# Reordering the start, the drain and the two layer norms of an 8-core mixer and feed-forward kernel

## What was changed

An activation on one element (table_set) loads the function table of ScalarE at chosen places: Exp before the parameters have landed, Silu ahead of turn 0, Sqrt at turn 31, Silu after the middle norm, Sqrt at the last feed-forward tile. POOL's copy of hm waits for dt instead of the low halves. The decays (on PE and ACT) stand before turn 0. Weight conversions move to other places in the turns. In the drain, DVE's order of scan, low_y and dt_hidden changes, and POOL's last weight subtraction (take_low(34)) moves in front of its last sum of squares. PE's products of the last tiles are split by token tile. Both layer norms interleave their two tiles in another order, and ACT finishes the first tile. There are fewer filler products.

```diff
@@ L146 @@
             def __init__(self, name):
-                self.st, self.mv = sb(name + "st", [P, CP, 6]), sb(name + "mv", [P, CP, 2])
+                self.st, self.mv, self.off = sb(name + "st", [P, CP, 6]), sb(name + "mv", [P, CP, 2]), sb(name + "off", [P, 1])
                 self.var, self.root, self.inv, self.sum, self.rs = [sb(name + n, [P, CP]) for n in ("var", "root", "inv", "sum", "rs")]
-                self.s = sems(name, "x st mv var root inv sum rs out")
+                self.s = sems(name, "x st mv var root inv sum rs off out0 out1")
+                self.done = [self.s["out0"], self.s["out1"]]
@@ L242 @@
+        def table_set(func):
+            nc.scalar.activation(warm[:], eps[:], func)
         def layer_norm_roots(act, x):
...
                 nc.scalar.activation(x.root[:, cp:cp + 1], x.mv[:, cp, 1:2], ACT.Sqrt, bias=eps[:], scale=0.25).then_inc(x.s["root"], 1)
+        def normalize_first(act, x):
+            act.wait_ge(x.s["rs"], 1)
+            act.wait_ge(x.s["off"], 1)
+            nc.scalar.activation(acc[:, 0, :], acc[:, 0, :], ACT.Identity, bias=x.off[:], scale=x.rs[:, 0:1]).then_inc(x.done[0], 1)
@@ L346 @@
+            act.wait_ge(c["eps"], 1)
+            table_set(ACT.Exp)
             act.wait_ge(t["par"], 16)
@@ L383 @@
                                      bias=bpar[:, i, 4:5], scale=bpar[:, i, 3:4]).then_inc(b["cv0"], 1)
+                if i == 0:
+                    act.wait_ge(g["a"], 1)
+                    nc.scalar.activation(val["ea"][:], val["a"][:], ACT.Exp, scale=-1.0).then_inc(g["ea"], 1)
@@ L393 @@
-            def silu_set():
-                act.wait_ge(c["eps"], 1)
-                nc.scalar.activation(warm[:], eps[:], ACT.Silu)
             def cells():
@@ L422 @@
+            decays()
+            table_set(ACT.Silu)
+            take_high(3)
             for k in range(NJ + LAG + 1):
...
                     residual()
-                if k == 0:
-                    act.wait_ge(g["a"], 1)
-                    nc.scalar.activation(val["ea"][:], val["a"][:], ACT.Exp, scale=-1.0).then_inc(g["ea"], 1)
                 if k < NJ:
...
                                          bias=par[:, k, 4:5], scale=par[:, k, 3:4]).then_inc(s["cv0"], 1)
-                if k == 0:
-                    decays()
-                    silu_set()
-                    take_high(3)
-                if LAG <= k < NJ - 1:
+                if LAG <= k < NJ + 1:
                     take_out_high(k + 3)
@@ L449 @@
                     if k < LAG:
+                        take_high(k + 4)
                         take_out_high(k + 3)
...
                     nc.scalar.activation(hs[:, k % RING, :], cv[:, k % 2].rearrange("p s l -> p (s l)"), ACT.Silu).then_inc(s["hs"], 1)
+                if k == NJ - 1:
+                    table_set(ACT.Sqrt)
                 if 0 <= u < NJ:
...
                     square(u)
-                if k < NJ - 2:
+                if LAG <= k < NJ:
                     take_high(k + 4)
             act.wait_ge(n["pv"], 1)
-            act.wait_ge(c["eps"], 1)
             for to, func, name in ((rms.root, ACT.Sqrt, "root"), (rms.var, ACT.Identity, "var")):
                 nc.scalar.activation(to[:], pv[:, :, 0], func, bias=eps[:], scale=0.25 / INTER).then_inc(rms.s[name], CP)
-            for i in (NJ + 2, NJ + 3):
-                take_high(i)
-                take_out_high(i)
             layer_norm_roots(act, mid)
+            normalize_first(act, mid)
             for cp in range(CP):
...
                 nc.scalar.activation(fhi[:, :, tile_cols(cp)], bank[:, cp, :].rearrange("p (k t) -> p k t", k=KE), ACT.Copy).then_inc(n["hi"], 1)
+            table_set(ACT.Silu)
@@ L480 @@
                     nc.scalar.activation(sg[:, m % 2, :], pgate[m % 2][:, 0:TOK], ACT.Silu).then_inc(f["sg"], 1)
+                if m == NM - 1:
+                    table_set(ACT.Sqrt)
                 i = m + 1 + NJ + 2
@@ L493 @@
             layer_norm_roots(act, last)
+            normalize_first(act, last)
@@ L644 @@
                 turn(part)
-            for part in range(len(PARTS)):
-                low_part(part)
+            low_part(0)
+            low_part(1)
             dve.wait_ge(c["par"], 16)
@@ L665 @@
             stt(v["un"], v["xb"], -1.0, v["xb"], ALU.mult, ALU.min).then_inc(g["un"], 1)
+            low_part(2)
             dve.wait_ge(g["ex"], 1)
@@ L722 @@
                 if LATE <= u < NJ - 1:
-                    dt_hidden(u + 1)
-                if LATE <= u < NJ - 1:
                     scan(u + 1)
-                if LATE <= u - 1 < NJ:
+                if u == LATE:
+                    low_y(u - 1)
+                if u == NJ:
                     low_y(u - 1)
@@ L751 @@
+                    if u == LATE - 1:
+                        scan(u + 1)
+                    if LATE < u < NJ:
+                        low_y(u - 1)
+                    if LATE <= u < NJ - 1:
+                        dt_hidden(u + 1)
                     if 1 <= u <= LATE:
@@ L761 @@
                     tt(y_of(u), y_of(u), sg[:, u % RING, :], ALU.mult).then_inc(s["y"], 1)
+                if u + 1 == 0:
+                    scan(0)
                 if k <= NJ:
                     take_out_low(k + 1)
-                if 0 <= u + 1 <= LATE:
+                if 0 < u + 1 < LATE:
                     scan(u + 1)
-                if 0 <= u < LATE:
+                if 0 <= u < LATE - 1:
                     low_y(u)
@@ L797 @@
-                def finish(cp):
-                    dve.wait_ge(x.s["rs"], cp + 1)
-                    ts(acc[:, cp, :], acc[:, cp, :], x.mv[:, cp, 0:1], x.rs[:, cp:cp + 1], ALU.subtract, ALU.mult).then_inc(x.s["out"], 1)
+                def offset():
+                    dve.wait_ge(x.s["rs"], 1)
+                    ts(x.off[:], x.mv[:, 0, 0:1], x.rs[:, 0:1], -1.0, ALU.mult, ALU.mult).then_inc(x.s["off"], 1)
+                def finish():
+                    dve.wait_ge(x.s["rs"], 2)
+                    ts(acc[:, 1, :], acc[:, 1, :], x.mv[:, 1, 0:1], x.rs[:, 1:2], ALU.subtract, ALU.mult).then_inc(x.done[1], 1)
...
                 stats(0)
+                moments(0)
                 total(1)
-                moments(0)
                 stats(1)
+                moments(1)
                 variance(0)
                 invert(x, 0)
-                moments(1)
+                variance(1)
                 newton(x, 0)
-                variance(1)
+                invert(x, 1)
                 scale(x, 0)
-                finish(0)
-                invert(x, 1)
                 newton(x, 1)
+                offset()
                 scale(x, 1)
-                finish(1)
+                finish()
@@ L847 @@
             def ffn_sum(cp):
-                dve.wait_ge(f["po"], NM + cp)
-                dve.wait_ge(mid.s["out"], cp + 1)
+                dve.wait_ge(f["po"], NM - 1 + cp)
+                dve.wait_ge(mid.done[cp], 1)
                 tt(acc[:, cp, :], acc[:, cp, :], po[cp], ALU.add).then_inc(last.s["x"], 1)
@@ L893 @@
-            pool.wait_ge(t["lo"], len(PARTS))
+            pool.wait_ge(g["dt"], 1)
             nc.gpsimd.tensor_copy(hm[:].rearrange("p k (s t) -> p k s t", s=NB), X2[:, 0:CHUNK].rearrange("p t k s -> p k s t")).then_inc(n["hm"], 1)
@@ L913 @@
                     take_low(k + 3)
-            take_low(NJ + 2)
+                if k == NJ + 1:
+                    take_low(NJ + 2)
             for m in range(NM):
@@ L1108 @@
                         pe.wait_ge(b["conv"], 6)
-                    out_products(o, 0)
-                    if o == NJ - 1:
+                    if o < NJ - 1:
+                        out_products(o, 0)
+                        pe.wait_ge(s["ylo"], o + 1)
+                        out_products(o, 1).then_inc(s["po"], 1)
+                    else:
+                        out_products(o, 0, tiles=[0])
                         pe.wait_ge(s["sq"], NJ)
                         squares(sq[:, o % 2], False).then_inc(n["pv"], 1)
-                    pe.wait_ge(s["ylo"], o + 1)
-                    out_products(o, 1).then_inc(s["po"], 1)
+                        out_products(o, 0, tiles=[1])
+                        pe.wait_ge(s["ylo"], o + 1)
+                        out_products(o, 1).then_inc(s["po"], 1)
...
             pe.wait_ge(rms.s["rs"], CP)
-            hold_clock(4, 2)
+            hold_clock(3, 2)
             for cp in range(CP):
                 pe.wait_ge(mid.s["x"], cp + 1)
-                hold_clock(6 + 3 * cp, 2)
+                hold_clock(5 + 2 * cp, 2)
             for cp in range(CP):
-                pe.wait_ge(mid.s["out"], cp + 1)
+                pe.wait_ge(mid.done[cp], 1)
                 for kk in range(KE):
...
                 mm.then_inc(n["B"], 1)
-                hold_clock(3 + 2 * cp, 2)
+                hold_clock(1 + 2 * cp, 2)
@@ L1151 @@
                         pe.wait_ge(mid.s["x"], CP)
-                    if u < NM - 1:
+                    if u < NM - 2:
```

(19 more changed lines are left out.)

## The program it belongs to

```python
h = _L0_tok_ref(x, ...)          # per token t: K = 2*Re(Ct @ exp(log(dA) * l)), 64 inputs -> 512 values
# mixer
proj = h @ W_in.T                # gate (4096), hidden (4096) + B, C (256), dt (64)
h_BC = silu(causal_conv4(proj[hidden, B, C]))
dt = clip(softplus(dt + dt_bias), 0);  At = -exp(A_log) * dt
Hdt = hidden * dt
M = (C @ B.T per chunk of 64) * exp(segsum(At))
Yd = M @ Hdt;  Yoff = C @ (states of the same chunk) * exp(cumsum(At))
y = Yd + Yoff + D * hidden
yf = y * silu(gate)
mix = (norm_w * yf * rsqrt(mean(yf*yf) + eps)) @ W_out.T
h = layernorm(h + mix)
# feed-forward
h = layernorm(h + (silu(h @ w_gate.T) * (h @ w_up.T)) @ w_down.T)
```

## Baseline

| | |
|---|---|
| time, median of 3 runs | 311.64 us (311.25 to 311.82) |
| the profiled execution's own time, and its span on the slowest core | 311.02 us, 309.5 us |
| spans of the 8 cores | 308.8 to 309.5 us |
| granted TensorE clock, mean of each core | 0.985 to 0.995 |
| busy: PE / DVE / ACT / POOL | 86% / 70% / 54% / 58% |
| chain that ended last: PE / DVE / issue / ACT | 70% / 15% / 8% / 4% |
| weight conversion to whi (ACT, L330), x49, mean | 1.058 us |
| weight subtraction to wlo (POOL, L863), x49, mean | 2.506 us |
| Newton step (DVE, L780) of the middle norm's second tile | 0.22 us |
| product that first follows a weight subtraction in the chain, after which the chain stays on PE for long / root of the mean square | 68.06 us / 222.06 us |
| last normalized tile written / end of the span | 307.08 us / 309.5 us |

### Profiler output for the unedited kernel

One profiled execution on the slowest core, in us unless ns is written; L12 is line 12 of the kernel. 1 busy time (PEld: TensorE's weight loads), 2 busy tenths in 40 slices (PEclk: granted clock), 3 DMA queues, 4 the chain that ended last, 5 costly groups with the idle time before them and its releaser, 6 DMA issues.

```text
span 309.5 us, 8500 instructions; the slowest of 8 cores (308.8 to 309.5 us)
## 1 busy us (share of the span) xinstructions
PE 267.3 (86%) x2497; PEld 240.0 (78%) x2497; DVE 218.1 (70%) x569; ACT 168.4 (54%) x357; POOL 178.5 (58%) x143
## 2 busy tenths in 40 slices
PE   0048789879999999999999999996789999999980
PEld 0048678768888888898888898984689899999970
DVE  2998589698889898988898989898484322333224
ACT  1330448867676767675767575742534554445312
POOL 0589826436565656565656556563141988888710
PEclk9999999999999999999999999999999999999997
DMA  6891025988749456476495535455100855300001
GB/s 125 267 334 50 4 102 117 212 296 161 216 125 237 153 201 172 174 184 193 114 204 182 184 118 191 121 191 160 43 3 16 295 202 204 104 0 3 0 1 68
DMA packets 10252, 44.32 MB, mean 143 GB/s; under 512 B 1760, under 2 KB 2656, under 8 KB 10208
## 3 DMA queue, kind: packets, MB, share of 16 engines
q1 hardware_dynamic: 10208, 43.79, 48.2%
HBM read 43.19 MB, written 0.59 MB: 141 GB/s over the span
## 4 chain that ended last, share of the span: by engine, by line
PE 70%; DVE 15%; issue 8%; ACT 4%; POOL 1%; DMA 1%; DVEq 1%; ACTq 0%; POOLq 0%
PE bank L204 40%; PE bank L1042 21%; PE bank L1093 3%; DVE bank L257 2%; PE bank L1048 2%; DVE cv L694 2%; DMA tok_par<-in_tokpar 1%; PE bank L990 1%; DVE tok_T L262 1%; POOL wlo L863 1%; DVE tok_T L256 1%; ACT whi L330 1%; DVE v_un L667 1%; DVE bank L751 1%; PE bank L935 1%
## 5 line engine op out<-in xcount | busy, mean ns | idle before, releaser
L863 POOL TENSOR_TENSOR wlo<-stage,whi 128x1024 fp32r<-128x1024 f32 x49 | 122.7, 2506 | 14.6 <-ACT whi L330 14.6
L204 PE MATMUL bank<-hhi,whi 128*128 128x268 f32 (+1 forms) x260 | 77.7, 299 | 1.1 <-POOL wlo L863 0.6
L204 PE MATMUL bank<-hhi,wlo 128*128 128x268 f32 (+1 forms) x260 | 74.2, 285 | 0.0
L204 PE MATMUL bank<-hlo,whi 128*128 128x268 f32 (+1 forms) x260 | 74.0, 285 | 0.0
L1042 PE MATMUL bank<-wohi,ys 128*128 128x512 f32 x192 | 70.7, 411 | 1.4 <-ACT ys L459 1.1
L908 POOL TENSOR_TENSOR M<-Z,G 128x256 f32<-128x256 f32 x32 | 23.5, 735 | 68.0 <-DVE Z L702 64.9
L330 ACT ACTIVATE whi<-stage 128x1024 fp32r<-128x1024 f32 x49 | 51.8, 1058 | 8.4 <-DMA stage<-in_w_mix 4.5
L694 DVE SCALAR_TENSOR_TENSOR cv<-bank,par,cv 128x256 f32<-128x256 f32 x96 | 46.4, 483 | 13.1 <-ACT cv L435 4.4
L204 PEld LDWEIGHTS bank<-hhi,whi 128*128 128x128 f32 x260 | 48.8, 188 | 7.4 <-issue 6.7
L204 PEld LDWEIGHTS bank<-hlo,whi 128*128 128x128 f32 x260 | 49.0, 189 | 0.1
L204 PEld LDWEIGHTS bank<-hhi,wlo 128*128 128x128 f32 x260 | 48.8, 188 | 0.0
(11 more groups left out here) (179 smaller groups left out, 482.1 us busy)
## 6 DMA issues: line engine op xcount, KB each, us to landing
stage<-in_w_mix SPq DMA_DIRECT2D x32, 768.0 KB, 6.0
stage<-in_w_ffn SPq DMA_DIRECT2D x16, 768.0 KB, 4.9
DEC<-decay SPq DMA_DIRECT2D x16, 256.0 KB, 7.5
stage<-in_w_bc SPq DMA_DIRECT2D x1, 512.0 KB, 6.7
out<-acc SPq DMA_DIRECT2D x2, 256.0 KB, 2.1
tok_x<-in_x SPq DMA_DIRECT2D x1, 136.0 KB, 3.6
par<-in_par SPq DMA_DIRECT2D x1, 128.0 KB, 6.8
w_dt<-in_w_dt SPq DMA_DIRECT2D x1, 128.0 KB, 5.6
```

The source lines that it names most:

```text
L204: mm = nc.tensor.matmul(outs, wx[i % WSLOTS][:, wcol], hx(k), start=(k == 0 and nth == 0), stop=(k == KE - 1 and nth == 2))
L863: tt(wlo[i % WSLOTS][:], stage[i % STAGES][:, 0:2 * E], whi[i % WSLOTS][:].bitcast(F32), ALU.subtract).then_inc(wt["lo"], 1)
```

## Timing with the edit

Change in run time: -1.6%.

The kernel after takes 306.40 us (median of 4 runs, 306.24 to 306.67), beside 311.64 us of the kernel before (median of 3). The ratio is 0.9835 with a 95% interval of 0.9816 to 0.9854, so 4.6 to 5.7 us were gained, 5.2 us by the medians. A fourth run of the kernel before, of 325.63 us, was in a slower state of the chip and is left out. The profiled execution took 306.39 us.

The account below looks back on a forecast made before the run. It took chains of small dependent steps, not TensorE's products, as the bound. Gains of 1.3 + 2.0 + 1.3 + 0.8 + 0.5 + 0.7 + 1.3 = 7.9 us, less 0.3 us, gave 304.0 us, range 302.4 to 306.4 us.

Parts of the forecast that it names:

- the start: Up to the first turns: Exp table load off the chain, 1.3 us, and v_un with the weight conversions, 2.0 us.
- the Exp table: Before the first Exp: a table load of 1.28 us costs nothing if done during the parameter transfer; 1.3 us gained.
- the drain: After the last turns: Sqrt load off the path, 1.3 us; fewer products and an earlier scan, perhaps 0.5 us.
- the Sqrt load: Drain and middle norm: the table load of 1.28 us leaves the path; 1.3 us in the sum.
- v_un and the conversions: Before turn 0 and in turns 0 to 2: softplus step freed from POOL's copy, conversions off the path; together 2.0 us.
- fewer products and an earlier scan: Drain: two products fewer ahead of the sums of squares and an earlier scan give perhaps 0.5 us.
- the middle norm's Newton step: Middle norm: a step of 1.05 us, held up by POOL's weight subtraction, falls to 0.22 us; 0.8 us gained.
- three products moved behind the first tile: End: three of the 15 last products, 0.233 us each, move behind the first tile; 0.7 us gained.
- the last Sqrt load: End: the table load of 1.28 us was on the chain and goes; 1.3 us gained.
- semaphore delays and the two stores: Taken off the summed gain: 0.3 us, the two stores now starting together.
- The way of ending slower: Feed-forward start: fewer filler products lower TensorE's clock, some 20 us at half rate, about 314 us; chance of slower 0.03.

## Review

### Why the prediction was right and wrong

The prediction said 304.0 us, 302.4 to 306.4 us; the kernel took 306.40 us, 5.2 us less than the 311.64 us of before. The direction was right, the size was not: by the ratio the time lies at the upper edge of the range or just past it, since 0.9835 of 311.64 us is 306.5 us. The terms of the sum were 7.9 us, less 0.3 us.

**The main cause of what was measured is the start.** All of the new start put into the kernel before took 308.27 us, 3.1 us less. Of it the Exp table, loaded while the parameters arrive, is 1.3 us: alone it took 310.00 us. The remaining 1.8 us need the copy of hm out of the way of the softplus step v_un, which fell from 1.96 to 0.29 us: with the copy put back in the kernel after, the time rose by 3.0 us. What is left of the gain lies in the drain, where the way from turn 3 to the first mixer sum fell by 1.46 us more (161.40 us with the new start alone, 159.94 us with all of the change). Of that, 1.33 us lie between TensorE's last product of the sums of squares and the first mixer sum, from where the Sqrt load of 1.28 us went; this is read from the timelines, the load was not moved alone.

**The start, predicted as 1.3 us for the Exp table and 2.0 us for v_un and the conversions: right in kind, and near in size.** It gave 1.3 and 1.8 us. The prediction said that most of v_un's gain is given back ahead of turn 0; the trace shows all of it. Counted from the first turning of X, v_a came 1.8 us sooner (7.86 against 9.63 us), but the first convolution of turn 0 came 0.3 us later (12.63 against 12.33 us). The gain was won between the convolutions of turns 1 and 2 and of turns 2 and 3, which moved together by 0.70 and 0.93 us, with the conversions out of the gap between hs and cv; that share was read from the traces and not run alone. From turn 0 to turn 1 nothing was won, 4.82 us before and after, as DVE's step wolo of turn 0 takes 2.9 us beside POOL's weight subtractions in both. The prediction had not counted that step.

That DVE's steps with two SBUF operands are the ones held up by POOL fits the traces: with the copy of hm put back v_un took 1.95 us again, and beside POOL's weight subtractions wolo took 2.90 us while convolution steps that read PSUM kept their 0.49 us. The Trainium skill says the same in "SBUF — State Buffer", section "SBUF: two separate sides", for a DVE step with two SBUF inputs against a POOL step that reads SBUF: the port pair that the two engines share is an exclusive lock, and the one that comes second waits for the whole instruction. The trace agrees: v_un, 0.29 us long without the copy, ended at 42.20 us in the kernel before, 0.16 us behind the end of the copy.

**The drain, predicted as 1.3 us for the Sqrt load and 0.5 us for fewer products and an earlier scan: 1.46 us, a little less.** The load gave 1.33 us and the rest 0.13 us. The prediction named what would block more, POOL's subtraction ahead of the last sum of squares, and TensorE did wait 0.75 us for that sum. But with this subtraction put behind the turns again the kernel took 307.34 us, 0.9 us more, as the root's Newton steps then took 1.79 us instead of 0.39 us beside it.

**The step that failed is the one on the norms and the end: 0.8 us for the middle norm's Newton step, 0.7 us for three products moved behind the first tile, and 1.3 us for the last Sqrt load.** The prediction took these off the path as if what replaced them cost nothing but 0.3 us for semaphore delays and the two stores. Together the three terms gave 0.1 us: 0.21 us from the first mixer sum to the first feed-forward product (8.46 and 8.25 us), 0.10 us lost from there to the first sum of the last norm (68.00 and 68.10 us), and 0.02 us behind it. New waits took the rest:

- The new order of the two norms, with the first tile finished by ACT. With the old order of both put back and all else kept, the kernel took 304.93 us, 1.4 to 1.5 us less than after. In the middle norm the second tile is finished about as soon in either order (5.66 and 5.73 us after the first mixer sum), but the first tile, 0.81 us on ACT behind all small steps, ends with it and not 1.3 us ahead. So the transposes that had overlapped with the second tile follow both. In the last norm the two stores start together, and the time from the last normalized tile to the end is 3.2 us instead of 2.4 us, where the prediction had put 0.3 us for stores and semaphores. With the old order the savings are there: the middle norm up to the first feed-forward product is 0.91 us shorter than before (7.55 against 8.46 us) and the last norm 1.07 us (8.04 against 9.11 us), beside the 0.8 and 1.3 us predicted. How much is the order and how much ACT's finish was not separated.
- The early Sqrt table at the last feed-forward tile. Its 1.28 us hold up ScalarE's copy of ys for tiles 14 and 15, so the last products wait for POOL. With the load moved behind these copies, it was still done in time for the root, and the kernel took 305.61 us; the way to the last norm's first sum was 0.73 us shorter. It was then 0.63 us shorter than before (67.37 against 68.00 us), so without this wait the three products give nearly the 0.7 us predicted.

These two are 1.75 and 0.73 us by the traces, 2.5 of the 2.7 us that the three terms missed. By the times they are 1.5 and 0.8 us. They were not run together.

The way of ending slower, half clock at the start of the feed-forward part, did not come: the clock was granted at 1.00 in that stretch, before and after. The 1.28 us of a table load was the same at each place where it stood. In "ScalarE: Activation LUTs", section "What ACT_TABLE_LOAD costs", the Trainium skill has about 1283 ns for it, whatever the set, and the trace agrees.

### What to carry to other kernels

Before you move a table load ahead of its use, ask what the engine owes to others in that slot. The same 1.28 us cost nothing while the parameters arrived, and 0.7 us when it stood in front of two copies that the next engines waited for. In a chain of small steps over two tiles, a tile that ends early is worth something if it lets the next engine start; an order or a second engine that makes both end together can cost more than the steps saved. Two stores that start together at the end cost 0.8 us here against two whose tiles are finished 1.3 us apart. DVE's steps with two SBUF operands were held up here by POOL's copy and weight subtractions, even steps on one column: place POOL's long instructions beside steps that read PSUM, and look for what they hit next when you move one. And when you measure a stretch, end it at an event of the engine that sets the pace: a stretch that ended at a DVE step showed 0.26 us of gain that TensorE never had.

### What was not expected of the hardware

- With the copy of hm put back, the same wait of 3.0 us of TensorE was followed by a granted clock of 0.5 for about 3 us on six cores and 6 us on one, and by the full clock on another (core 3), in one execution. A 1.7 us delay became 2.8 us in the median core.
- In the drain single cores fall to a granted clock of 0.50 to 0.58 over 2 us and others don't, in the kernels before and after alike (before: 0.55 on core 1 from 210 to 212 us; after: 0.50 on core 1 from 208 to 210 us, 1.00 on core 0); in the run with POOL's subtraction put back, the core that fell took 161.18 us from turn 3 to the first mixer sum and the others 160.41 to 160.56 us.
- ACT's finish of a 128x512 tile took 0.81 us, DVE's 0.55 us. In the last norm ACT's started 0.38 us after the offset that it waits for was written (300.39 to 300.77 us), in the middle norm 0.09 us after it. There the profile names DVE's second scale factor as what ScalarE waited for, though ScalarE's instruction asks only for the first. Why is open.
